# The y, residual and x chain of a projection and feed-forward stage laid over three pipeline steps

## The diff under test

The chain from y over its root, the residual and the roots of x stood in two steps; now the mean square of y is taken in step s, the root of y and the residual in step s + 1, and the roots of x and the normalised chunk in step s + 2. What follows moves by one step, and the pipeline has 14 steps instead of 13. The operations of a step are put in another order on each engine. The additions of 1e-5 to the mean square of y and of 1e-30 to the hidden sum move from GpSimd to VectorE, the second one reading PSUM. `weight_low(0)` and `weight_low(1)` keep their step numbers, and `weight_low(2)` still stands behind the loop.

```diff
@@ -1128,7 +1128,7 @@
              "r2s", "r2"))
         moe_in, prep, max_ready, max_turned, diag_ready, max_all, scale_ready, w_high, ones_set = (sem("xw_" + n) for n in (
             "in", "prep", "max", "turned", "diag", "all", "scale", "high", "ones"))
-        STEPS = NC + 5
+        STEPS = NC + 6
 
         def tiles(c):
             return slice(CT * c, CT * (c + 1))
@@ -1210,19 +1210,19 @@
             for s in range(STEPS):
                 if within(s):
                     attended(s)
-                if within(s - 3):
-                    up(s - 3, 0)
+                if within(s - 4):
+                    up(s - 4, 0)
                 if within(s):
                     projected(s)
+                if within(s - 5):
+                    sum_rows(s - 5)
                 if within(s - 4):
-                    sum_rows(s - 4)
+                    up(s - 4, 1)
                 if within(s - 3):
-                    up(s - 3, 1)
-                if within(s - 2):
-                    turned(s - 2)
-                if within(s - 4):
-                    sum_columns(s - 4)
-                    down(s - 4)
+                    turned(s - 3)
+                if within(s - 5):
+                    sum_columns(s - 5)
+                    down(s - 5)
                 if s == 8:
                     pe.wait_ge(max_ready, 1)
                     pe.wait_ge(a_done, NC)
@@ -1285,22 +1285,22 @@
                                scale=w_scale[:, i:i + 1]).then_inc(w_high, 1)
 
             for s in range(STEPS):
+                if within(s):
+                    attended(s)
+                if within(s - 4):
+                    gelu(s - 4, 0)
+                if within(s):
+                    square_y(s)
+                if within(s - 4):
+                    gelu(s - 4, 1)
                 if within(s - 1):
                     square_x(s - 1)
-                if within(s):
-                    attended(s)
                 if within(s - 3):
-                    gelu(s - 3, 0)
-                if within(s):
-                    square_y(s)
-                if within(s - 3):
-                    gelu(s - 3, 1)
-                if within(s - 2):
-                    high(s - 2)
-                if within(s - 3):
-                    square_h(s - 3)
+                    high(s - 3)
                 if within(s - 4):
-                    keep(s - 4)
+                    square_h(s - 4)
+                if within(s - 5):
+                    keep(s - 5)
                 if 10 <= s < 13:
                     weight_high(s - 10)
 
@@ -1312,6 +1312,8 @@
             def mean_square_y(c):
                 dve.wait_ge(sqy_done, c + 1)
                 dve.tensor_reduce(v1[:, tiles(c)], squares[:, 0, :, :], AX.X, ALU.add).then_inc(v1_done, 1)
+                dve.wait_ge(v1_done, c + 1)
+                dve.tensor_scalar(v1[:, tiles(c)], v1[:, tiles(c)], 1e-5, None, ALU.add).then_inc(r_plus, 1)
 
             def residual(c):
                 dve.wait_ge(r_done, c + 1)
@@ -1349,6 +1351,7 @@
 
             def mean_square_h(c):
                 dve.wait_ge(v_ready, c + 1)
+                dve.tensor_scalar(r2[:, tiles(c)], ps_r[:, 0:CT], 1e-30, None, ALU.add).then_inc(hv_plus, 1)
                 dve.tensor_copy(hv[:, tiles(c)], ps_r[:, 0:CT]).then_inc(hv_done, 1)
 
             def mean_square_z(c):
@@ -1398,32 +1401,33 @@
                                             ALU.mult, ALU.subtract))
 
             for s in range(STEPS):
+                if within(s - 2):
+                    mean_square_x(s - 2)
+                if within(s - 7):
+                    variance_2(s - 7)
+                if within(s - 6):
+                    mean_square_z(s - 6)
                 if within(s - 1):
-                    mean_square_x(s - 1)
-                if within(s - 6):
-                    variance_2(s - 6)
+                    residual(s - 1)
                 if within(s - 5):
-                    mean_square_z(s - 5)
-                if within(s - 4):
-                    sums_out(s - 4)
-                if within(s - 1):
-                    norm_scale(s - 1)
+                    sums_out(s - 5)
                 if within(s):
                     mean_square_y(s)
-                    residual(s)
                 if within(s - 2):
-                    low(s - 2)
+                    norm_scale(s - 2)
+                if within(s - 3):
+                    low(s - 3)
+                if within(s - 5):
+                    mean_square_h(s - 5)
                 if within(s - 4):
-                    mean_square_h(s - 4)
-                if within(s - 3):
-                    hidden_low(s - 3)
+                    hidden_low(s - 4)
                 if 3 <= s < 6:
                     weight_max(s - 3)
                 if s == 8:
                     weight_top()
                 if s == 9:
                     weight_scales()
-                if 11 <= s:
+                if 11 <= s < 13:
                     weight_low(s - 11)
             weight_low(2)
             variance_2(NC - 1)
@@ -1433,8 +1437,6 @@
             pool.memset(ones[:], 1.0).then_inc(ones_set, 1)
 
             def y_root(c):
-                pool.wait_ge(v1_done, c + 1)
-                pool.tensor_scalar(v1[:, tiles(c)], v1[:, tiles(c)], 1e-5, 1.0, ALU.add, ALU.mult).then_inc(r_plus, 1)
                 pool.wait_ge(r_plus, c + 1)
                 pool.tensor_tensor(r1[:, tiles(c)], v1[:, tiles(c)], w.mhalf[:, tiles(c)], ALU.pow).then_inc(r_done, 1)
 
@@ -1461,8 +1463,6 @@
                 pool.tensor_copy(hh[:, c % 2, :, :], hid[:, c % 2, :, :]).then_inc(hh_done, 1)
 
             def hidden_root(c):
-                pool.wait_ge(hv_done, c + 1)
-                pool.tensor_scalar(r2[:, tiles(c)], hv[:, tiles(c)], 1e-30, 1.0, ALU.add, ALU.mult).then_inc(hv_plus, 1)
                 pool.wait_ge(hv_plus, c + 1)
                 pool.tensor_tensor(r2[:, tiles(c)], r2[:, tiles(c)], w.half[:, tiles(c)], ALU.pow).then_inc(hv_root, 1)
 
@@ -1472,16 +1472,17 @@
 
             for s in range(STEPS):
                 if within(s - 1):
-                    x_roots(s - 1)
-                    normalised(s - 1)
-                if within(s):
-                    y_root(s)
-                if within(s - 3):
-                    hidden_high(s - 3)
+                    y_root(s - 1)
+                if within(s - 2):
+                    x_roots(s - 2)
+                if within(s - 7):
+                    z_root(s - 7)
+                if within(s - 2):
+                    normalised(s - 2)
+                if within(s - 4):
+                    hidden_high(s - 4)
                 if within(s - 6):
-                    z_root(s - 6)
-                if within(s - 5):
-                    hidden_root(s - 5)
+                    hidden_root(s - 6)
             z_root(NC - 1)
             pool.wait_ge(r2_done, NC)
```

## The program it belongs to

```python
x = L0_attn_x
x = x + _layernorm(_L0_attn_ref(_layernorm(x), Wq, Wk, Wv, Wo, ...))   # ends with o @ Wo, the y below
x = x + _layernorm(_L0_ffn_ref(_layernorm(x), w_up, w_down))
x = x + _layernorm(_L1_attn_ref(...))
x = x + _layernorm(_L1_ffn_ref(...))

def _ternary_linear(x, w):
    ...
    x_norm = x / (rms + EPS)
    return jnp.einsum('bsd,fd->bsf', x_norm, w_q)
h = jax.nn.gelu(_ternary_linear(x, w_up), approximate=False)
return _ternary_linear(h, w_down)
```

## Baseline

| quantity | before |
|---|---|
| median of 3 runs | 1637.87 us (1635.57 to 1641.69) |
| the profiled execution: its time, its span | 1638.4 us, 1636.6 us |
| VectorE busy over the span | 1195.1 us (73%) |
| ScalarE busy over the span | 1313.2 us (80%) |
| GpSimd busy over the span | 453.4 us (28%) |
| TensorE busy over the span | 1398.4 us (85%) |
| the stage's first GpSimd operation starts at | 1016.76 us |
| the stage's last GpSimd operation starts at | 1139.93 us |

### One profiled run, no edit

The page is one execution under the profiler, slowest core; times in us unless marked ns, Lnnn a source line. Parts: engine busy times, 40 slices in busy tenths (PEclk is TensorE's granted clock), DMA queues, the critical chain, the costliest instruction groups (busy, mean ns, idle before and its releaser), DMA issues. The chain is left out here.

```text
span 1636.6 us, 26309 instructions
## 1 busy us (share of the span) xinstructions
PE 1398.4 (85%) x9107; PEld 505.6 (31%) x9107; DVE 1195.1 (73%) x2303; ACT 1313.2 (80%) x1517; POOL 453.4 (28%) x457
## 2 busy tenths in 40 slices
PE   5579999999999999999999997575454758999996
PEld 3312222222222222222222222443223633444443
DVE  6476786687669678877976874576765678888876
ACT  2379999999999999999999996554499834666664
POOL 6400000000000010000000000575642534656665
PEclk8789999999999999999999998687787759999998
DMA  3311100100100010000001001000000017657671
GB/s 89 120 39 44 33 14 17 23 19 7 24 19 16 15 24 20 7 23 20 15 15 24 19 6 47 37 1 0 0 0 0 1 32 173 131 102 161 136 131 25
DMA packets 75898, 66.73 MB, mean 41 GB/s; under 512 B 38230, under 2 KB 53334, under 8 KB 75382
## 3 DMA queue, kind: packets, MB, share of 16 engines
q1 hardware_dynamic: 74860, 64.52, 17.2%
q10 hardware_dynamic: 912, 0.57, 0.1%
HBM read 53.62 MB, written 9.31 MB: 38 GB/s over the span
## 5 line engine op out<-in xcount | busy, mean ns | idle before, releaser
L862 ACT ACTIVATE prob<-ps_s 128x1024 f32<-128x1024 f32 x976 | 906.4, 1058 | 12.4 <-PE ps_s L781 6.4
L806 PE MATMUL ps_o<-prob,vts 128*32 128x512 f32 x3904 | 545.7, 605 | 1.0 <-ACT prob L862 1.0
L781 PE MATMUL ps_s<-qts,kts 64*128 64x512 bf16 x2048 | 345.4, 385 | 29.0 <-ACT prob L862 7.5
L1043 POOL TENSOR_TENSOR ors<-ovar,minus_half 128x4 f32<-128x4 f32 x64 | 64.6, 1009 | 850.8 <-DVE ovar L906 850.8
L781 PEld LDWEIGHTS ps_s<-qts,kts 64*128 64x128 bf16 x2048 | 79.4, 93 | 422.6 <-ACT prob L862 277.5
L2237 POOL TENSOR_TENSOR d_all<-s_sb,d_all 128x512 f16<-128x512 f32 x136 | 158.8, 1168 | 122.3 <-ACT d_all L1799 122.2
L937 DVE SCALAR_TENSOR_TENSOR series<-series,rest 128x1024 f32<-128x1024 f32 x144 | 176.4, 1225 | 5.0
L1864 ACT ACTIVATE py_w<-py_w,g_scale 128x512 f32<-128x512 f32 x128 | 84.6, 661 | 74.0 <-PE py_w L1643 73.7
L806 PEld LDWEIGHTS ps_o<-prob,vts 128*32 128x32 f32 x3904 | 80.0, 108 | 168.2 <-issue 168.2
L2113 DVE TENSOR_TENSOR s_sb<-py_w,d_all 128x512 f32<-128x512 f32 x128 | 88.0, 688 | 35.6 <-ACT py_w L1864 30.9
L2118 DVE SCALAR_TENSOR_TENSOR s_sb<-py_w,h_scale,s_sb 128x512 f32<-128x512 f32 x136 | 102.1, 751 | 10.9 <-ACT s_sb L1868 6.4
(11 more groups left out here) (310 smaller groups left out, 2069.8 us busy)
## 6 DMA issues: line engine op xcount, KB each, us to landing
d_all<-w_by_expert SPq DMA_DIRECT2D x62, 512.0 KB, 8.4
q_by_part<-q_parts SPq DMA_DIRECT2D x8, 384.0 KB, 2.8
k_by_part<-k_parts SPq DMA_DIRECT2D x8, 384.0 KB, 3.0
kts<-k_by_part SPq DMA_DIRECT2D x32, 96.0 KB
qts<-q_by_part SPq DMA_DIRECT2D x64, 48.0 KB
xs<-in_x SPq DMA_DIRECT2D x8, 256.0 KB, 6.1
kts<-k_by_part SPq DMA_DIRECT2D x32, 64.0 KB
qts<-q_by_part SPq DMA_DIRECT2D x64, 32.0 KB
```

Source lines behind the costliest of these rows:

```text
L781: last = pe.matmul(ps_s[:, 2 * buf + i, :], kts[rows, hp, kt * P:(kt + 1) * P], qts[rows, qp, r * 512:(r + 1) * 512], start=True, stop=True)
L806: mm = pe.matmul(ps_o[VW * j:VW * (j + 1), r, :], vts[:, hp, kt, :], weights, start=(kp == 0), stop=(kp == KP - 1))
L862: act.activation(prob[:, m % RING, :, :].rearrange("p a n -> p (a n)"), ps_s[:, 2 * (n % BUFS):2 * (n % BUFS) + 2, :].rearrange("p a n -> ...
L1043: pool.tensor_tensor(ors[:], ovar[:], minus_half[:], ALU.pow).then_inc(ors_ready, 1)
```

## A guess before measuring

No engine is full in the 124 us stage; a ring of waits through three engines bounds it. Gains of 4, some 12 and 4, minus 4 for fill, give some 16, less 2 for contention: 14 us, 1624 us (1614 to 1634).

## Timing with the edit

The edit saved 0.6% of the run time.

| quantity | before | after |
|---|---|---|
| median | 1639.78 us (6 runs) | 1629.95 us (6 runs, 1627.32 to 1631.68) |
| ratio, 95% interval | | 0.994 (0.9919 to 0.9961) |
| the profiled execution: its time, its span | 1638.4, 1636.6 us | 1628.81, 1627.0 us |
| GpSimd busy over the span | 453.4 us | 444.2 us |
| last attention root to first residual of the next stage | 1014.36 to 1141.46: 127.1 us | 1014.73 to 1132.93: 118.2 us |

The changed kernel is 9.8 us faster by the medians. The profiled spans differ by 9.6 us; 8.9 us of that is the stage itself. The median before is now that of six runs, 1639.78 us; the three runs on record before the change had 1637.87 us.

What follows compares the result with a forecast made beforehand.

Steps and rivals of the forecast that it cites:

- over half a per cent: Whole kernel: faster by over 0.5%, chance 0.74; within 0.5% had 0.21, slower 0.05.
- the ring: Stage from 1016.8 to 1141 us: a chain through three engines, residual to next residual, takes 10.5 us a step.
- The second ring: What remains after the change: cast, subtraction, mean square and roots of x, next chunk, next cast; 9.7 us a step.
- The first steps: First four steps of the stage: shorter because residual and roots of x overlap, some 12 us.
- the full ones: Five steps with a full set of chunks in flight: about 0.8 us won in each, 4 us.
- the extra step: One more step of pipeline fill, partly hidden: minus 4 us; its whole cost would be 10 us.
- The end: End of the stage, where VectorE waits for the weight halves: one weight pass now runs earlier, 4 us won.
- The 2 us taken off for contention: Deduction of 2 us for contention from a gain of some 16 us, leaving 14.

## Review

### Why the prediction was right, and which term was not

The forecast was 1624 us in a range of 1614 to 1634, faster; 1629.95 was measured, 9.8 us faster than before (ratio 0.994, 0.9919 to 0.9961). The gain forecast was 14 us, taken off the 1637.87 us of three runs; six runs gave 1639.78 us, so 1.9 of the 6 us between forecast and measurement lie in that starting value and 4.2 in the gain. Whether the gain is over half a per cent, as held most likely, the interval leaves open.

The main cause of the gain is the one forecast. In the kernel before, each chunk's root of y on GpSimd stood behind the normalised chunk, and the residual on VectorE waited for it, 14.2 us over the stage; the mean square and the roots of x, and so the next normalised chunk, came behind the residual and closed the ring. The new layout takes the root of y and the residual out of it, and 3.2 us of that wait are left. With the layout alone and the additions left on GpSimd the kernel took 1632.78 us against 1639.91. With the layout kept but the root of y and the residual put back behind the normalised chunk and its scale it took 1652.38 us, with 15.3 us of that wait; this is slower than before the change, since there the late residual also delayed ScalarE's cast, so it shows that the early places are needed and not their exact worth. With the additions moved and nothing else it took 1640.09 us: no gain. The two changes do not simply add, though: in the profiled executions the stage was 1.2 us longer with the additions alone, 4.1 us shorter with the layout alone and 8.9 us shorter with both.

**The second ring was right, with one link changed.** The forecast said that GpSimd's cast of the hidden values, VectorE's subtraction and the mean square and roots of x would then set a step of 9.7 us, and that the subtraction may hold GpSimd. With all chunks in flight the steps took 9.64, 9.28 and 9.44 us. In the first two the root of y behind the cast was held, 2.25 us instead of 1.01, and in the 9.28 us step GpSimd had no gap at all: its own list was the limit there. Only in the third did it wait for the mean square of x behind the subtraction (2.47 us), as forecast. By the Trainium skill, "SBUF — State Buffer", section "Who interferes with whom", a VectorE instruction with two inputs in SBUF contends with a GpSimd instruction that reads SBUF. The trace agrees: the held root ended 0.87 us after the 2.29 us subtraction, nearly its whole own length.

**The first steps were put too high, the full ones too low.** The forecast had 12 us less 4 us for the extra step, 8 in all, to be set against the 5.8 us measured up to the first cast. It had 4 us in the full steps; 6.1 were measured from the first cast to the fifth. One shift explains most of both: of the three scans of the expert weights on VectorE, 2.41 us each, one now falls before the first cast, where it delays the fill, and one full step is free of it. Counted in its old place the terms would be 8.2 and 3.7 us, an estimate from these numbers. Together they make 11.9 us, against 12 forecast.

**The end was the term that failed.** The forecast said 4 us more at the end, because one weight pass runs earlier. In fact 3.0 us were given back. The gain that it named is there and was put too high: from ScalarE's last copy of y to the next stage it takes 7.80 us instead of 10.33, 2.5 us less, one pass of 2.48 us. What it left out is what the pass and the other weight work now stand ahead of. They kept their step numbers while the chunks moved by one step: the scales on VectorE came ahead of the sums that TensorE waits for, the first weight half (2.11 us) on ScalarE ahead of the last gelu, and the first weight pass on VectorE ahead of the last chunk's sums. TensorE idled 3.30 us, its clock fell to 1.2 GHz behind that, and the product with `down` took 3.57 us instead of 1.95; the last two casts came 11.36 us apart instead of 7.77. With the weight work one step later they were 9.18 us apart and the kernel took 1624.56 us (ratio to the kernel before 0.9909, 0.9877 to 0.9942). The remaining 1.4 us are put down to TensorE's wait of 2.40 us that is left and the clock behind it; no run took that wait away, so this part is not shown.

**The 2 us taken off for contention** had no separate place in the trace: the hold by the subtraction was already in the 9.7 us.

So the sum was 8 + 4 + 4 - 2 = 14 us, and the stage gave 5.8 + 6.1 - 3.0 = 8.9 us. Another 1.1 us of the profiled spans' difference fell behind the stage, with no cause shown; the attention before it took 0.4 us more.

### What to carry to other kernels

When a step of a software pipeline takes longer than any of its engines is busy, write down the ring of waits that closes from one step to the next, and look for the operation in it that could have been done a step ago; moving it pays down to the next ring or the next full engine, and no further. Work that is pinned to step numbers beside the pipeline must be moved along when a stage is added, or it lands ahead of the last chunks. Taking a small operation off an engine can gain nothing where it is only the one that happens to stand in a hold, because the next one takes its place: moving the additions alone took 1640.09 us against 1639.91. It may still pay once the order around it has changed: on top of the new layout the same move went with 2.8 us by the medians (their intervals overlap) and 4.8 us of the stage in the profiled executions.

### What the runs showed of the hardware

- A TensorE wait can cost more than itself. The wait is for VectorE's copy of the sums; the clock is the one granted in the product with `down` right behind it. In the changed kernel 3.30 and 3.43 us of wait were followed by 0.50 and 0.52 of full clock (1.2 GHz for most or all of the product, which took 3.6 us instead of 1.95), 2.56 us by 0.74, and 2.08 and 0.76 us by 1.00. The length of this one wait does not settle it: in the kernel before, 1.68 us was followed by 0.63, and 1.04 us by 1.00. By the Trainium skill, "TensorE: Matmul & The Clock Gate", section "HAM oscillation — how this bites in real kernels", waits between bursts of matmuls make the clock fall and the next burst start slow; these traces agree for the longer waits, and 2.08 us with no fall shows that not every wait does it.
- The hold of GpSimd by VectorE can go the other way. Once, in the kernel with the additions alone, VectorE's multiply and add over 4 elements a partition took 1.80 us instead of 0.16, from 0.11 us after the start of GpSimd's 1.89 us cast to its end (the row below). A root on GpSimd did not do this: the subtraction that starts 0.07 us after the hidden root in the changed kernel took its usual 2.29 us.

```profile
1108.80 1.80 DVE L1367 SCALAR_TENSOR_TENSOR r<-hv,r 128x4 f32<-128x4 f32 x1
```
